# Block-diagonal x0 of a DLRM interaction kernel: one broadcast product a chunk on POOL in place of eight masked copies a tile on ScalarE

## The edit

`diagonal` moves from ScalarE to POOL. It now makes the part of `x0_diag` of one chunk, with one `tensor_tensor` multiplication of 128 x 312 elements, in which x0T is broadcast over the eight blocks and the mask over the 39 fields. It is the first instruction of a chunk on POOL, ahead of the chunk's first sum, and waits until x0T is kept and the G product of four chunks before is done. ScalarE's copy of the next x0T waits, in addition, for the products of the tile before; the G product waits for one product of POOL in place of four signals of ScalarE.

```diff
--- before.py
+++ after.py
@@ -353,6 +353,14 @@
             def add(dst, one, other):
                 pool.tensor_tensor(dst, one, other, ALU.add).then_inc(pool_done, 1)
 
+            def diagonal(n):
+                pool.wait_ge(misc_kept, KEPT["x0", n // CHUNKS])
+                wait(pool, g_done, n - CHUNKS + 1)
+                shape = [P, CHUNK_ROWS, FIELDS]
+                x0 = x0T[:, n // CHUNKS % 2, n % CHUNKS * FIELDS:(n % CHUNKS + 1) * FIELDS]
+                pool.tensor_tensor(x0_diag[:, n % CHUNKS, :, 0:FIELDS], x0.unsqueeze(1).to_broadcast(shape),
+                                   mask_sb[:].unsqueeze(2).to_broadcast(shape), ALU.mult).then_inc(diag_ready, 1)
+
             def product(n, a):
                 return products[:, (3 * n + a) % S_RING, :]
 
@@ -364,6 +372,9 @@
                 gather_next()
             for n in range(ALL_CHUNKS):
                 done = POOL_PER_CHUNK * n
+                if n == 0:
+                    pool.wait_ge(const_in, CONSTANTS * DMA_INC)
+                diagonal(n)
                 pool.wait_ge(a_done, A_PER_CHUNK * n + 3)
                 wait(pool, pool_done, done - 1)
                 add(sum_a[:], product(n, 0), product(n, 1))
@@ -423,14 +434,8 @@
             def keep_x0(t):
                 act.wait_ge(x0_turned, t + 1)
                 wait(act, d_done, 4 * D_PER_CHUNK * CHUNKS * (t - 1))
+                wait(act, diag_ready, CHUNKS * (t - 1))
                 copy(x0T[:, t % 2, :], bank_m[:, 0:CHUNKS * FIELDS]).then_inc(misc_kept, 1)
-
-            def diagonal(t, rows):
-                wait(act, g_done, CHUNKS * t)
-                x0 = x0T[:, t % 2, :].rearrange("p (s j) -> p s j", j=FIELDS)
-                for b in rows:
-                    last = nc.scalar.activation(x0_diag[:, :, b, 0:FIELDS], x0, ACT.Copy, scale=mask_sb[:, b:b + 1])
-                last.then_inc(diag_ready, 1)
 
             def take_group(t, c, g):
                 n = CHUNKS * t + c
@@ -529,8 +534,6 @@
                         keep_g(n - 1)
                         if n % (PER_BLOCK * CHUNKS) == 0:
                             keep_pooled_x2(n // (PER_BLOCK * CHUNKS) - 1)
-                    if 10 <= s < 14:
-                        diagonal(t, range(2 * (s - 10), 2 * (s - 10) + 2))
                     if has_next and s == X0_AT:
                         keep_x0(t + 1)
 
@@ -733,7 +736,7 @@
 
             def g_product(n):
                 pe.wait_ge(pool_done, POOL_PER_CHUNK * (n + 1))
-                pe.wait_ge(diag_ready, 4 * (n // CHUNKS + 1))
+                pe.wait_ge(diag_ready, n + 1)
                 pe.wait_ge(misc_kept, KEPT["g", n] - 1)
                 mm(bank_m[:, 0:CHUNK_ROWS * G_COLUMNS], x2T[:, n % X2T_RING, :],
                    x0_diag[:, n % CHUNKS].rearrange("p b j -> p (b j)"), start=True, stop=True).then_inc(g_done, 1)
```

## What the kernel has to compute

```python
def _cin_layer(X0, Xi, W, b):            # H = 128, F0 = 39
    Wr = W.reshape(H, F0_, Fi)
    return jnp.einsum('hjk,bjd,bkd->bhd', Wr, X0, Xi) + b[None, :, None]
X0 = embedded_features                   # (512, 39, 16)
for W, b in Ws:                          # three layers
    Xi = _cin_layer(X0, Xi, W, b)
    res.append(Xi.sum(axis=2))
...
h = jnp.concatenate([z, dense_ctx], axis=1)
h = jnp.maximum(h @ W_top1 + b_top1, 0.0)
h = jnp.maximum(h @ W_top2 + b_top2, 0.0)
y = h @ W_top3
```

## Baseline

| what | value |
|---|---|
| median of 3 runs | 749.25 us (747.68 to 749.83) |
| the profiled execution's own time | 748.45 us |
| its span | 746.6 us |
| TensorE matmul busy | 676.3 us (91%) |
| VectorE busy | 583.8 us (78%) |
| ScalarE busy | 502.6 us (67%) |
| POOL busy | 515.2 us (69%) |
| chain that ended last | PE 42%, DVE 23%, ACT 19%, issue 8%, POOL 6% |
| of the chain, masked copies (ACT x_diag L432) | 3% |

### One profiled run, no edit

One profiled execution on the slowest core, in us unless ns is written; L12 is line 12 of the kernel. 1 busy time (PEld: TensorE's weight loads), 2 busy tenths in 40 slices (PEclk: granted clock), 3 DMA queues, 4 the chain that ended last, 5 costly groups with the idle time before them and its releaser, 6 DMA issues.

```text
span 746.6 us, 11256 instructions
## 1 busy us (share of the span) xinstructions
PE 676.3 (91%) x3093; PEld 500.5 (67%) x3093; DVE 583.8 (78%) x1727; ACT 502.6 (67%) x1475; POOL 515.2 (69%) x485
## 2 busy tenths in 40 slices
PE   3767998999998999999898999999899999999998
PEld 1345766666676786667676786667676786777765
DVE  1628999988999848998899858998899858979830
ACT  1636777677777748687767748777778748776732
POOL 6775888878887847877787747877755535656630
PEclk9877999999999999999999999999999999999999
DMA  7220000000000000000000000000000200000000
GB/s 241 84 66 3 4 4 2 4 3 4 4 3 3 3 2 4 4 3 3 2 4 3 3 3 3 3 3 4 2 1 1 86 7 1 0 1 2 0 1 0
DMA packets 8776, 10.72 MB, mean 14 GB/s; under 512 B 3792, under 2 KB 7504, under 8 KB 8457
## 3 DMA queue, kind: packets, MB, share of 16 engines
q1 hardware_dynamic: 3593, 8.68, 3.5%
q0 software_dynamic: 5120, 1.32, 1.9%
HBM read 9.99 MB, written 0.00 MB: 13 GB/s over the span
## 4 chain that ended last, share of the span: by engine, by line
PE 42%; DVE 23%; ACT 19%; issue 8%; POOL 6%; DMA 1%; DVEq 0%; ACTq 0%; POOLq 0%; SPq 0%
DVE sum_d L612 14%; PE bank L723 8%; PE bank L725 8%; PE bank L724 8%; ACT products L451 7%; POOL feat L345 5%; PE bank L746 5%; DVE z_low L580 3%; PE bank L738 3%; ACT x_diag L432 3%; ACT z_high L411 3%; ACT G L388 2%; PE bank L698 2%; DVE z_high L585 2%; PE bank L691 2%
## 5 line engine op out<-in xcount | busy, mean ns | idle before, releaser
L612 DVE SCALAR_TENSOR_TENSOR sum_d<-bank,x0T,sum_d 128x128 f32<-128x128 f32 x1280 | 345.3, 338 | 22.3 <-PE bank L725 22.2
L451 ACT ACTIVATE products<-bank,x0T 128x128 f32<-128x128 f32 x768 | 221.5, 380 | 151.9 <-PE bank L725 151.2
L723 PE MATMUL bank<-w_high,x_high 128*128 128x512 f32 (+1 forms) x640 | 277.3, 433 | 12.1 <-DVE sum_d L612 8.7
L725 PE MATMUL bank<-w_high,x_low 128*128 128x512 f32 (+1 forms) x640 | 249.5, 390 | 0.0
L724 PE MATMUL bank<-w_low,x_high 128*128 128x512 f32 (+1 forms) x640 | 248.9, 389 | 0.0
L345 POOL DMA_INDIRECT feat<-in_tables,idx x160 | 169.2, 1058 | 34.8 <-issue 20.7
L354 POOL TENSOR_TENSOR sum_a<-products 128x512 f32<-128x512 f32 x64 | 85.5, 1337 | 129.6 <-ACT products L451 129.6
L723 PEld LDWEIGHTS bank<-w_high,x_high 128*128 128x128 f32 x640 | 122.0, 191 | 46.9 <-DVE sum_d L612 11.8
L724 PEld LDWEIGHTS bank<-w_low,x_high 128*128 128x128 f32 x640 | 121.9, 190 | 24.9
L725 PEld LDWEIGHTS bank<-w_high,x_low 128*128 128x128 f32 x640 | 121.2, 189 | 24.9
L612 DVE SCALAR_TENSOR_TENSOR sum_d<-bank,x0T,first_products 128x128 f32<-128x128 f32 x256 | 71.9, 341 | 49.5 <-ACT first_products L451 25.7
(11 more groups left out here) (67 smaller groups left out, 564.2 us busy)
## 6 DMA issues: line engine op xcount, KB each, us to landing
feat<-in_tables,idx POOLq DMA_INDIRECT x160, 2.4
G<-in_w SPq DMA_DIRECT2D x1, 2496.0 KB, 11.3
w_sb<-in_w SPq DMA_DIRECT2D x1, 2496.0 KB, 9.4
feat<-in_wt SPq DMA_DIRECT2D x1, 768.0 KB, 4.6
feat<-in_wt SPq DMA_DIRECT2D x1, 512.0 KB, 6.1
G<-in_w0a SPq DMA_DIRECT2D x1, 448.0 KB, 3.6
G<-in_w0b SPq DMA_DIRECT2D x1, 448.0 KB, 4.5
G<-in_selections SPq DMA_DIRECT2D x1, 438.3 KB, 5.3
```

What stands on the lines that cost most here:

```text
L451: last = nc.scalar.activation(dst[:, at + i * HID:at + (i + 1) * HID], src[:, i * HID:(i + 1) * HID], ACT.Copy, scale=x0_column(t, c, j))
L612: nc.vector.scalar_tensor_tensor(sum_d[:, n % 2, at], src[:, at], x0_column(t, c, j), so_far, ALU.mult, ALU.add).then_inc(d_done, 1)
L723: mm(dst, x1_high[:, t % 2, at], w1_high[:, cols], start=True, stop=False)
L725: mm(dst, x1_low[:, t % 2, at], w1_high[:, cols], start=False, stop=True).then_inc(p_full, 1)
```

## Forecast, written ahead of the run

No single engine was taken to bound the steady part; its chain passes between TensorE (42%), VectorE (23%) and ScalarE (19%). The sum was 749.25 - 11 + 3, about 741 us, range 732 to 751.

## Measured

The edit hardly moved the run time (-0.47%).

| kernel | median, us | lowest to highest, us | runs | ratio of times to before |
|---|---|---|---|---|
| before | 747.95 | 747.02 to 749.87 | 20 | |
| after | 743.64 | 742.49 to 748.25 | 20 | 0.9953 (95% interval 0.9943 to 0.9963) |

The change saves 4.3 us, 0.5%.

The account below looks back on a forecast made before the run.

Parts of the forecast that it names:

- About half of the 22 us that the chain holds comes back, 11 us.: Steady part: ScalarE's masked copies hold about 22 us of the chain that ended last; removing them gains 11 us.
- The reason that was given: Where the copies end, VectorE already works without a gap and TensorE soon runs matmuls end to end, taking over the chain.
- POOL's new work is mostly hidden in its waits, 0.95 to 1.0 us a product.: POOL: 64 products, about 63 us in all, should mostly fit where it waits for ScalarE's products once a chunk.
- The warning that POOL is nearly full in the chunks with three gathers: First 14 chunks, three gathers each: the new products nearly fill POOL.
- VectorE beside POOL costs 3 us.: z_low subtractions beside POOL's new work: at most 17 us more VectorE time, 3 us of it reaching the end.
- -11 + 3: Whole run: 11 us gained from the copies, 3 us lost on VectorE, from 749.25 to about 741 us.

## Afterwards

### Why the prediction was right in direction, and what it mis-sized

**The outcome.** The change saves 4.3 us (747.95 to 743.64 us) because taking the copies off ScalarE gains 9.1 us and putting the product on POOL gives 4.6 to 5.1 us back. Both halves were measured alone: with the block-diagonal x0 made by nobody after tile 0 the kernel took 738.75 us against 747.81 (8.1 us by the ratio of times, 9.1 by the medians), and with POOL's product added to a kernel that kept ScalarE's copies it took 752.50 us (5.1 us by the ratio, 4.7 by the medians).

**"About half of the 22 us that the chain holds comes back, 11 us."** The measure is 8.1 to 9.1 us, somewhat less. The reason that was given fits the profile: where the copies go, others take over the chain that ended last. ScalarE's share of it fell from 19% to 9%, and it was TensorE's that rose, from 42% to 53%; VectorE's fell from 23% to 19%. With the copies left out in odd tiles alone 4.9 us were gained, in even tiles alone 4.2 (3.1 by the ratio). In an odd tile the copies cost about 1 us of the 2.0 us that the chain of before shows; in an even one 0.2 to 0.6 us while VectorE has gathered rows to split, and 1.2 us when it has none.

**"POOL's new work is mostly hidden in its waits, 0.95 to 1.0 us a product."** A product took 0.74 us in the mean, 0.71 in the median, shorter than a sum of 256 columns with less to do (0.86 in the mean). It fits as forecast: POOL's wait for ScalarE's products shrank from 129.6 to 82.7 us, about the products' 47.4 us. The warning that POOL is nearly full in the chunks with three gathers stood only in words and had no term in the sum, and the profile of after bears it out: TensorE waited 2.10 us there for x2T, the sums' result that POOL makes, and then ran at the 1.2 GHz level for some 3.5 us. One gather fewer in three of those chunks gave a time lower by 1.5 us (medians) to 2.8 us (ratios); part of that is a price that the gathers had without the product.

**"VectorE beside POOL costs 3 us."** This is the term that was mis-sized. It was the only one for what POOL's new work gives back, and that was 4.6 to 5.1 us, half or more of what ScalarE's relief was worth. The mechanism, POOL's new work lengthening VectorE's operations with two operands in SBUF, is at work in two ways. One is the product's own reading. In the four chunks from 539 us on, a VectorE operation beside the product took 1.34 us in place of 0.81, and these chunks took 0.56 us more than with no product; with a zeroing in its place, which reads nothing, it was 0.81 us again and the chunks took 0.02 us more. The other is that the product occupies POOL for 0.7 us ahead of the chunk's first sum and so moves the sums, which read as well, onto VectorE's operations. In the four chunks from 204 us on, one of these took 1.73 us in place of 1.07, and the chunks took 0.59 us more. The zeroing shows that moving alone can cost: the kernel with it took 744.36 us, 3.9 us more than with nothing there. But the two profiles with zeroing and with nothing are 6.0 us apart, and 3.0 of these arose in one place near the end, where the product cost 0.4 us; so it does not show that the product's 4.6 us have this cause. The profiles with the product and with nothing are 7.6 us apart, and 3.6 of these lie in the twelve chunks before 204 us, where POOL's fullness and two falls of the clock come in besides VectorE.

**The sum.** -11 + 3 against a measured -9.1 + 4.7 by the medians. Both terms erred to the optimistic side, by 1.9 and 1.7 us, so that the forecast gain of 8 us is not quite twice the measured one. The time came out closer than the gain, and that is luck: the three runs that the sum started from had a median of 749.25 us, 1.3 us above the 747.95 of twenty, and this took back a part of the error.

**What is left open.** That the lengthened VectorE operations are what carries POOL's time to the end is inferred, from places where one of them and the time grew by about the same. Their total is no measure of it: between 66 and 700 us it was 144.4 us in the changed kernel and 136.8 without the product, but 145.9 in the kernel before with ScalarE's copies left out in odd tiles, which at 742.89 us was no slower. No kernel kept POOL as busy while it spared VectorE. How much of the loss in the chunks with three gathers is the product's is open too, as no kernel without the product ran with fewer gathers. Nor was it tried why the clock fell after a wait of 1.82 us in one execution and not in another.

### What to carry to other kernels

Work that moves from one engine to another has two prices, and each can be measured by itself: leave the work out altogether, and do it on both engines at once. Here they were -9.1 and +4.7 us, and they added up to the change. Where two kernels cost the same in all, compare them stretch by stretch before giving them one cause: the product and the zeroing lost their time in different places. An engine that waits once in every step has room, but what is put ahead of its work moves that work in time; ask what the moved instructions will then run beside, above all on VectorE and POOL, and look separately at the stages where that engine has extra duties, as the chunks with three gathers here.

### What the runs showed of the hardware

- A product on POOL of 128x312 with both operands broadcast took 702 ns at least; sums without broadcast took 740 ns in the median for 256 columns and about 1290 ns for 512. So the broadcast product was no slower than a sum of fewer columns; a product without broadcast was not run.
- A zeroing of 128x640 on POOL took 632 ns and lengthened no VectorE subtraction that started during it (0.68 us in five cases), while a reading product did (0.91 to 0.99 us in five). A 128x640 operation of VectorE took 1.34 us beside the product and 0.81 with the zeroing at the same place.
- TensorE's granted clock fell to 0.50 after TensorE had waited 1.82 us in one execution (and again after 2.10 us), and stayed full after a wait of the same length at the same place in another kernel, and after one of 1.68 us in before. After waits of 2.37 us near the end it fell with the zeroing and stayed full with product and copies. It fell for about 3.5 us; some six matmuls took 0.43 in place of 0.23 us.
